# The largest-score search is issued in the first attention's block, and its first query products leave VectorE

### Which function is being tuned?

```python
iq = (hidden_states @ idx_wq_w).reshape(b, s, 16, 128)
ik = hidden_states @ idx_wk_w
idx_scores = einsum('bqn,bnqk->bqk', iw, relu(einsum('bqnd,bkd->bnqk', iq, ik))) * 128 ** -0.5
_, topk_idx = lax.top_k(where(causal, idx_scores, -inf), 128)
mask = topk_mask & causal
q = (rmsnorm(x @ q_a_w) @ q_b_w)              # 32 heads, 128 plain and 64 rotated features
q_pe = rope_interleaved(q_pe, pos)            # x0*cos - x1*sin, x1*cos + x0*sin
scores = (q_nope @ k_nope + q_pe @ k_pe) * 192 ** -0.5
attn = softmax(where(mask, scores, -inf)) @ v  @ o_w
```

### Which lines change?

`TopK.vector` holds the search, and VectorE now runs it in `attention0`, at the head of the first group; between its second and third round VectorE does its share of splitting the first group's weights. The tables and the first group's weights are loaded in the indexer's block (`Opening`). The first group's 8 query products are made without VectorE: ScalarE copies the whole 128 x 512 product out of PSUM, TensorE swaps the rows by a matmul with a permutation matrix, ScalarE copies the swapped rows, and GpSimd does both multiplications, the addition and the low part (`first_queries`). TensorE waits for the finished mask ahead of the first scores. The search's buffers share a region with `lt_pj` and the attention's `oh` and `ol`, so that they live on into `attention0`. The other 7 groups are as before. Core of the diff:

```diff
@@ VectorE, attention0
+                    if first:
+                        topk.vector(dve, lambda r: weights() if r == 1 else None)
+                    else:
+                        weights()
-                    for k in range(NQ):
+                    for k in range(0 if first else NQ):
@@ SyncE: in indexer, after the loads of its heads
+                opening.sync(sp)
@@ GpSimd, attention0
+                def first_queries():
+                    def low(k):
+                        h, toks = k // 2, slice(k % 2 * HALF, (k % 2 + 1) * HALF)
+                        pool.wait_ge(q_hi, k + 1)
+                        pool.wait_ge(q_full, k + 3)
+                        nc.gpsimd.tensor_tensor(ql[:, h, toks], qf[:, k % 2, :], f32(qh[:, h, toks]), ALU.subtract
+                                                ).then_inc(q_lo, 1)
+                    for k in range(NQ):
+                        par = k % 2
+                        pool.wait_ge(q_plain, k + 1)
+                        if k >= 2:
+                            pool.wait_ge(q_lo, k + 1)
+                        nc.gpsimd.tensor_tensor(halves(vc[pe_rows, par, :]), halves(qf[pe_rows, par, :]), wide(cosq),
+                                                ALU.mult).then_inc(q_cos, 1)
+                        pool.wait_ge(q_cos, k + 1)
+                        if k:
+                            low(k - 1)
+                            pool.wait_ge(q_lo, k + 2)
+                        pool.wait_ge(q_swap, k + 1)
+                        nc.gpsimd.tensor_tensor(halves(sw[pe_rows, par, :]), halves(sw[pe_rows, par, :]), wide(sinq),
+                                                ALU.mult).then_inc(q_sin, 1)
+                        pool.wait_ge(q_sin, k + 1)
+                        nc.gpsimd.tensor_tensor(qf[pe_rows, par, :], vc[pe_rows, par, :], sw[pe_rows, par, :], ALU.add
+                                                ).then_inc(q_full, 1)
+                    low(NQ - 1)
@@ TensorE, attention0
+                    def permute(k):
+                        pe.wait_ge(q_plain, k + 1)
+                        if k:
+                            pe.wait_ge(q_swap, k)
+                        pe.matmul(swapped_bank, swap[:, :], qf[:, k % 2, :], start=True, stop=True).then_inc(permuted, 1)
...
                         passes(pe, slot((k + 2) % 4), pairs).then_inc(q_prod, 1)
+                        if first and k:
+                            permute(k - 1)
...
+                    if first:
+                        pe.wait_ge(topk.compared, 2)
                     scores(g, 0)
@@ ScalarE, attention0
+                    def swapped(k):
+                        act.wait_ge(permuted, k + 1)
+                        act.wait_ge(q_full, k + 1)
+                        nc.scalar.activation(sw[pe_rows, k % 2, :], swapped_bank[pe_rows, :], ACT.Copy).then_inc(q_swap, 1)
+                    for k in range(NQ if first else 0):
+                        act.wait_ge(q_prod, k + 2)
+                        act.wait_ge(q_lo, k + 1)
+                        nc.scalar.activation(qf[:, k % 2, :], slot((k + 2) % 4), ACT.Copy, scale=scales[:, 0:1]
+                                             ).then_inc(q_plain, 1)
+                        if k:
+                            swapped(k - 1)
+                            q_high(k - 1)
+                    if first:
+                        swapped(NQ - 1)
```

More of the change, by code:

```diff
@@ L124, in at_least, with __init__, place @@
         eng.wait_ge(sem, value)
+class Region:
+    def __init__(self, c, ctx, words, name="region"):
+        self.c = c
+        self.base = -(-c.nc.sbuf_base // 32) * 32
+        ctx.enter_context(c.nc.sbuf_tensor(name, [P, words], F32))
+    def place(self, name, word, shape, dtype=F32):
+        return self.c.nc.alloc_sbuf_tensor_at(name, shape, dtype, offset=self.base + 4 * word)
 class Norm:
@@ L607, in _ @@
                 sums(TT - 1)
[L610 to L619, removed]
 class Chunks:
@@ L828, in _, with latents @@
                         ahead.norm.sums(dve, t)
-def latents(c, norm):
+def latents(c, norm, spare):
     nc = c.nc
@@ L842, in latents @@
         wh, wl = sb("wh", [P, KT, PROJ], F32R), sb("wl", [P, KT, PROJ], F32R)
-        pj, junk, ss = sb("pj", [P, TT, PROJ]), sb("junk", [P, Q_RANK]), sb("ss", [P, 2, TT])
+        pj, junk, ss = spare.place("lt_pj", 0, [P, TT, PROJ]), sb("junk", [P, Q_RANK]), sb("ss", [P, 2, TT])
         qw, kw, cos, sin = sb("qw", [P, Q_RANK]), sb("kw", [P, KV_RANK]), sb("cos", [P, 2, ROPE]), sb("sin", [P, 2, ROPE])
@@ L985, in _, with __init__, vector @@
                 nc.vector.tensor_tensor(c.VL[:, :, :], c.V[:, :, :], f32(c.VH[:, :, :]), ALU.subtract).then_inc(v_hi, 1)
-def indexer(c):
+class TopK:
+    ROUNDS = TOPK // 8
+    def __init__(self, c, ctx, spare):
+        self.c = c
+        self.same, self.score, self.work = (spare.place(f"ix_{n}", at, [P, B, S]) for n, at in
+                                            (("same", 0), ("score", 2 * T), ("work", 3 * T)))
+        self.max8 = ctx.enter_context(c.nc.sbuf_tensor("ix_max8", [P, B, 8], F32))
+        sem = lambda n: c.sem(f"ix_{n}")
+        self.base, self.masked, self.found, self.replaced, self.compared = (sem("base"), sem("masked"), sem("found"),
+                                                                            sem("replaced"), sem("same"))
+    def vector(self, dve, between):
+        c, nc = self.c, self.c.nc
+        score, work, same, max8 = self.score, self.work, self.same, self.max8
+        dve.wait_ge(self.base, 1)
+        nc.vector.tensor_copy(score[:, :, :], work[:, :, :]).then_inc(self.base, 1)
+        dve.wait_ge(self.base, 2)
+        for r in range(self.ROUNDS):
+            for b in range(B):
+                if r:
+                    dve.wait_ge(self.replaced, (r - 1) * B + b + 1)
+                nc.vector.max(max8[:, b, :], work[:, b, :]).then_inc(self.found, 1)
+            for b in range(B):
+                dve.wait_ge(self.found, r * B + b + 1)
+                nc.vector.match_replace(work[:, b, :], max8[:, b, :], work[:, b, :], 10 * NEG).then_inc(self.replaced, 1)
+            between(r)
+        dve.wait_ge(self.replaced, self.ROUNDS * B)
+        nc.vector.tensor_tensor(same[:, :, :], score[:, :, :], work[:, :, :], ALU.is_equal).then_inc(self.compared, 1)
+        dve.wait_ge(self.compared, 1)
+        dve.wait_ge(self.masked, 2)
+        nc.vector.tensor_scalar(c.mask[:, :, 1, :], same[:, :, :], NEG, None, ALU.mult).then_inc(self.compared, 1)
@@ new lines, with __init__, load, sync @@
+class Opening:
+    def __init__(self, c, ctx):
+        self.c = c
+        sb = lambda n, s: ctx.enter_context(c.nc.sbuf_tensor(f"a0_{n}", s, F32))
+        self.raw, self.cosq, self.sinq = sb("raw", [P, R0]), sb("cosq", [P, S]), sb("sinq", [P, S])
+        self.tables, self.loaded = c.sem("a0_tables"), c.sem("a0_loaded")
+    def load(self, sp, g):
+        sp.dma_start(self.raw[:, :], self.c.ins["group0"][g:g + 1, :, :].rearrange("o p n -> (o p) n")
+                     ).then_inc(self.loaded, 16)
+    def sync(self, sp):
+        sp.dma_start(self.cosq[64:128, :], self.c.ins["query_cos"]).then_inc(self.tables, 16)
+        sp.dma_start(self.sinq[64:128, :], self.c.ins["query_sin"]).then_inc(self.tables, 16)
+        self.load(sp, 0)
@@ L994, in indexer @@
+def indexer(c, topk, opening):
     nc = c.nc
@@ L1001, in indexer @@
         relu = sb("relu", [P, 2, B, S])
-        score, work, same = sb("score", [P, B, S]), sb("work", [P, B, S]), sb("same", [P, B, S])
-        max8 = sb("max8", [P, B, 8])
+        score, work, base, masked = topk.score, topk.work, topk.base, topk.masked
         loaded = [sem("loaded0"), sem("loaded1")]
@@ L1007, in indexer @@
         scored, relued, summed = sem("scored"), sem("relu"), sem("summed")
-        base, masked, found, replaced, compared = sem("base"), sem("masked"), sem("found"), sem("replaced"), sem("same")
         beside = Beside(c.dequant, 0, lambda k: k % c.dequant.STEPS % 3 == 0, 0, (7, 6, 7))
@@ L1188, in _, with attention0 @@
                 adds(IDX_H - 1, 1)
[L1190 to L1210, removed]
+def attention0(c, topk, opening, spare):
     nc = c.nc
@@ L1224, in attention0 @@
         sem = lambda n: c.sem(f"a0_{n}")
-        raw = sb("raw", [P, R0])
+        raw, cosq, sinq = opening.raw, opening.cosq, opening.sinq
         o = 0
@@ L1240, in attention0 @@
         qf, vc, sw = sb("qf", [P, 2, HALF]), sb("vc", [P, 2, HALF]), sb("sw", [P, 2, HALF])
-        cosq, sinq = sb("cosq", [P, S]), sb("sinq", [P, S])
+        swap, scales = sb("swap", [P, P]), sb("scales", [P, 1])
         qh, ql = sb("qh", [P, G0, T], F32R), sb("ql", [P, G0, T], F32R)
@@ L1245, in attention0 @@
         p0h, p0l, p1 = sb("p0h", [P, 2, 2, S], F32R), sb("p0l", [P, 2, 2, S], F32R), sb("p1", [P, 2, 2, P])
-        oh, ol = sb("oh", [P, NPR, T], F32R), sb("ol", [P, NPR, T], F32R)
```

(84 more changed lines are left out.)

### What did one profiled run look like?

How to read it: one execution, slowest core, us unless ns; L and a number is a source line. 1 busy time by engine, 2 the same in 40 slices (tenths; PEclk the granted TensorE clock), 3 DMA queues, 4 the chain that set the end, 5 groups by cost and what they waited for, 6 DMA issues and landing times. The chain is left out here.

```text
span 2671.2 us, 38512 instructions
## 1 busy us (share of the span) xinstructions
PE 2373.8 (89%) x13546; PEld 1970.9 (74%) x13578; DVE 1565.7 (59%) x3018; ACT 1205.3 (45%) x2497; POOL 860.4 (32%) x959
## 2 busy tenths in 40 slices
PE   5589439988898986899799999999999999998998
PEld 3456227766676665688689898988888898987786
DVE  6566866676666765633366666566666666666421
ACT  1345126666565663322355454545454554543311
POOL 0022035355443542003053534434352525321000
PEclk8799769999999998899899999999999999999999
DMA  4022010111101100301101000010101010002200
GB/s 152 21 80 67 20 65 5 56 48 49 51 21 52 52 17 32 109 22 33 40 9 40 10 30 19 1 40 9 40 9 40 9 40 9 9 9 59 72 0 32
DMA packets 64046, 98.68 MB, mean 37 GB/s; under 512 B 6778, under 2 KB 35194, under 8 KB 62330
## 3 DMA queue, kind: packets, MB, share of 16 engines
q1 hardware_dynamic: 54074, 78.50, 9.0%
q10 hardware_dynamic: 9792, 17.83, 2.1%
HBM read 84.51 MB, written 15.99 MB: 38 GB/s over the span
## 5 line engine op out<-in xcount | busy, mean ns | idle before, releaser
L1957 POOL TENSOR_SCALAR a_prob<-a_prob,a_rec 128x768 f32<-128x768 f32 x256 | 233.8, 913 | 587.0 <-DVE a_rec L2226 587.0
L2121 ACT ACTIVATE a_ph<-psum 128x768 fp32r<-128x768 f32 x256 | 208.0, 812 | 429.6 <-PE psum L1998 429.6
L2231 DVE TENSOR_TENSOR a_pl<-psum,a_ph 128x768 fp32r<-128x768 f32 x256 | 244.9, 957 | 116.4 <-ACT a_ph L2121 116.1
L2220 DVE TENSOR_REDUCE a_nmax<-psum 128x1 f32<-128x768 f32 x256 | 244.3, 954 | 54.7 <-PE psum L87 53.6
L87 PE MATMUL psum<-a_ph,a_vh 128*128 128x256 f32 x768 | 234.7, 306 | 10.4 <-DVE a_ol L2237 9.3
L2114 ACT ACTIVATE a_prob<-psum,a_nmax 128x768 f32<-128x768 f32 x256 | 230.0, 898 | 17.6 <-DVE a_nmax L2220 16.4
L87 PE MATMUL psum<-a_pl,a_vh 128*128 128x256 f32 x768 | 216.7, 282 | 0.0
L87 PE MATMUL psum<-a_ph,a_vl 128*128 128x256 f32 x768 | 216.7, 282 | 0.0
L1998 PE MATMUL psum<-ident,a_prob 128*128 128x128 f32 x1536 | 211.3, 274 | 5.4 <-DVE a_pl L2231 2.8
L1998 PEld LDWEIGHTS psum<-ident,a_prob 128*128 128x128 f32 x1536 | 178.6, 140 | 23.1 <-issue 10.5
L87 PE MATMUL psum<-a_kh,a_qh 128*128 128x384 f32 x512 | 173.6, 339 | 1.4 <-DVE a_ql L2245 1.4
(11 more groups left out here) (280 smaller groups left out, 6593.9 us busy)
## 6 DMA issues: line engine op xcount, KB each, us to landing
a_raw<-in_group SPq DMA_DIRECT2D x8, 2048.0 KB, 8.2
a_raw<-in_group SPq DMA_DIRECT2D x8, 1536.0 KB, 7.4
g_wl<-dequantised SPq DMA_DIRECT2D x22, 512.0 KB, 3.6
dq_v<-in_nf ACTq DMA_DIRECT2D x35, 256.0 KB, 2.7
dequantised<-dq_turned ACTq DMA_DIRECT2D x33, 256.0 KB, 2.1
a_raw_o<-in_wo SPq DMA_DIRECT2D x16, 512.0 KB, 3.7
ix_raw<-in_idx_wq SPq DMA_DIRECT2D x16, 256.0 KB, 2.7
g_wl<-dequantised SPq DMA_DIRECT2D x44, 48.0 KB, 2.2
```

What stands on the lines that cost most here:

```text
L1957: nc.gpsimd.tensor_scalar(prob[:, v % 2, :], prob[:, v % 2, :], rec[:, v % 2:v % 2 + 1], 1.0, ALU.mult, ALU.mult).then_inc(normed, 1)
L2121: nc.scalar.activation(key_tiles(ph[:, (v // 2) % 2, :, (v % 2) * P:(v % 2 + 1) * P]), turned_banks, ACT.Copy).then_inc(pt_hi, 1)
L2220: nc.vector.tensor_reduce(nmax[:, s:s + 1], c.psum[:, 2 * s:2 * s + 2, 0:HK], mybir.AxisListType.XY, ALU.max, negate=True).then_inc(maxed, 1)
L2231: nc.vector.tensor_tensor(key_tiles(pl[:, m, :, cols]), turned_banks, f32(key_tiles(ph[:, m, :, cols])), ALU.subtract).then_inc(pt_lo, 1)
```

### How long did it take before?

| | |
|---|---|
| time, median of 3 | 2672.5 us |
| the profiled execution: time, span | 2672.99 us, 2671.2 us |
| TensorE matmul busy over the span | 2373.8 us (89%) |
| VectorE, ScalarE, GpSimd busy | 1565.7, 1205.3, 860.4 us |
| slice 5 of 40 (267 to 334 us): tenths busy PE, DVE, ACT, POOL | 4, 8, 4, 2 |
| granted TensorE clock, mean of the span | 0.955 |

### What was predicted before the run?

One engine at a time bounds the stretch before the first softmax; afterwards GpSimd does, at 6.7 us a product. Saving 30 to 31 us there gives 2672.5 - 30.5 = 2642 us, range 2632 to 2654.

### What happened to the run time?

The kernel now needs 1.2% less time.

The changed kernel takes 2641.51 us (median; 2640.86 to 2644.26), against 2673.26 us of the kernel before in the same sessions: a ratio of 0.9884, 95% interval 0.9867 to 0.9901. That is 31.8 us less.

What follows compares the result with a forecast made beforehand.

Steps and rivals of the forecast that it cites:

- What hides behind the search: Ahead of the first softmax: loads, weight products and query products leave the serial path beside the search, saving 30 to 31 us.
- GpSimd as the bottleneck: First group's query products: four 1.3 us operations plus 1.5 us idle, 6.7 us each, 54 in all, last addition near 364.
- the collision: GpSimd beside VectorE: uncertain whether they slow one another; an addition beside a VectorE subtraction took 1.61 us instead of 1.29.
- The search is off the path: VectorE's search in the first group: lengthened by 1.7 us, it ends near 350 us and hides entirely.
- The rival, that both engines slow one another: SBUF competition doubles search and GpSimd times from 310 us; first scores near 400 or later, about 2680 us; slower: 0.04.

### Why was the prediction right, and two small terms that it left out?

The kernel was forecast at 2642 us and took 2641.5, which is closer than single executions agree (2640.9 to 2644.3). The main cause of the 31.8 us is that VectorE's search, 46.2 us of `max` and `match_replace`, now runs beside the loads, the weight products and the query products that all have to precede the first softmax. With the products held back until the search was over, and all else as changed, the kernel took 2680.6 us, 39 more than with the overlap and 7 more than before the change.

**What hides behind the search.** The forecast said that 30 to 31 us go, as the stretch ahead of the softmax is serial and adds to the end one for one. The stretch from the first `max` to the last high part of the queries shrank from 95.3 to 63.4 us. Its parts, added one after another: loads issued earlier, 8.5 us (2660.6 us in all, a median lower than this part explains by some 5 us that were not traced); search moved beside weight products and splits, 9.9 us more (2654.1 us); query products off VectorE, 13.5 us more (2641.5 us). Entering the attention's block before the search costs 1.1 us of it again. The start of the last weight-block reduction in the indexer (`dq_amax`), before and after the change:

```profile
294.13 0.68 DVE L455 TENSOR_REDUCE dq_amax<-dq_v 128x8 f32<-128x512 f32 x1
...
296.62 0.68 DVE L467 TENSOR_REDUCE dq_amax<-dq_v 128x8 f32<-128x512 f32 x1
```

From there to the first `max` it is 6.9 us (296.6 to 303.5) instead of 5.8 (294.1 to 300.0). With the loads early and the search left in the indexer's block it was 5.9 (297.2 to 303.1), so it is the block crossing that costs. It was not in the forecast. The gain at the last high part, counted from this reduction, is 30.8 us, within the 30 to 31 of the forecast.

**GpSimd as the bottleneck.** Forecast: four operations of 1.3 us and 1.5 us idle, 6.7 us a product and 54 for eight, because its inputs pass through two copies of ScalarE. Measured: 1.27 us and 1.54 us, 6.75 us a product. The last addition was forecast near 364 us and ended at 366.9, and that is no error of the turn. The search started 3.5 us later than before: 2.5 us because the block ahead of it came later in this execution, and 1.1 by the block crossing. The early loads, which are issued in that block, do not explain the 2.5: in the other five changed kernels that were profiled, all with the same loads, this reduction starts anywhere from 293.7 to 297.2 us. The whole chain on GpSimd, from 314.6 to 366.9 us, took 52.4 us instead of 54, as its first and last turns are short, and in spite of 1.3 us lost by a collision (below); so the short turns make up for the collision here. A third product buffer, with ScalarE's copy of the swapped rows one place earlier, took out the idle time and brought the turn to 5.3 us and the kernel to 2628.5 us. This shows that the turn sets the end.

**The search is off the path.** Forecast: it ends near 350 us and hides entirely. It ended at 355.0 us with its mask, 3.5 us of that by the late start and 1.4 by the collision below, and the softmax began at 370.9. With 2 of its 16 rounds the kernel took 2640.7 us, within 1 us of the 16.

**The rival, that both engines slow one another.** From the first `max` to the comparison at its end, weight splits included, the search took 48.1 us beside a busy GpSimd, and 48.1 us with GpSimd idle, when the products were held back. GpSimd's turn was 6.75 us with the search and 6.72 without. Only the last two instructions of the search collide. The timeline of the changed kernel there:

```profile
351.01 1.27 POOL L1361 TENSOR_TENSOR a_sw<-a_sw,a_sinq 64x512 f32<-64x512 f32 x1 [1.54 <-ACT a_sw L1580]
...
351.66 1.70 DVE L1019 TENSOR_TENSOR ix_same<-ix_score,ix_work 128x1024 f32<-128x1024 f32 x1
352.36 2.12 POOL L1364 TENSOR_TENSOR a_qf<-a_vc,a_sw 64x512 f32<-64x512 f32 x1
353.39 1.64 DVE L1022 TENSOR_SCALAR mask<-ix_same 128x1024 bf16<-128x1024 f32 x1
354.44 1.71 POOL L1354 TENSOR_TENSOR a_vc<-a_qf,a_cosq 64x512 f32<-64x512 f32 x1
```

The comparison of two SBUF tensors (L1019, 1.23 us before) starts while GpSimd multiplies until 352.28 us, and takes 1.70; GpSimd's addition then takes 2.12 instead of 1.27, until 354.48; the mask's multiplication (L1022, 0.69 before) takes 1.64 and ends at 355.03; GpSimd's next takes 1.71. Each one lasts, to some 0.15 us, as if it began when the other engine's had ended. The Trainium skill, "SBUF — State Buffer", section "Who interferes with whom", states that VectorE contends with a GpSimd instruction that reads SBUF only with two SBUF inputs or in a two-port mode, that one input outside such a mode doesn't, and that the shared ports are an exclusive lock. The trace agrees: nothing lost over 46.2 us of `max` and `match_replace`, and turns taken at the comparison. That the mask's multiplication is in a two-port mode fits its 0.69 us for 1024 elements, against the comparison's 1.23, but no run here isolates it. The forecast had named the collision only as an uncertainty, from an addition that took 1.61 us instead of 1.29 before the change; it cost the chain 1.3 us.

**The sum against the span.** The first exponential before the change was:

```profile
399.00 0.37 ACT L1507 ACTIVATE a_prob<-psum,a_nmax 128x128 f32<-128x128 f32 x1 [0.92 <-DVE a_nmax L1623]
```

There the profiled execution of the changed kernel is 28.1 us ahead (370.86 for 399.00), not 31; the span is 30.9 us shorter. The difference is not the change's. Of the profiled pair, the changed one came 2.5 us late to the search (296.6 us instead of 294.1, above), and the one before lost as much later, where its granted clock dropped. The attention's seventh group before:

```profile
core 0: us, PE busy (x) PEld busy (x) DVE busy (x) ACT busy (x) POOL busy (x), PEclk, DMA share, GB/s
...
853.00:905.00 52.00, 44.76 (x216) 32.05 (x216) 35.31 (x66) 26.43 (x47) 25.39 (x18) 0.93 0.14 47
```

and a stretch of the same length from the same place of the program after:

```profile
825.00:877.00 52.00, 44.20 (x228) 30.55 (x229) 37.45 (x71) 28.37 (x56) 25.35 (x18) 1.00 0.16 56
```

The clock was granted at 0.93 of full speed, on average, in the first and at full speed, 2.4 GHz, in the second; the program is the same there, and in its 52 us the first gets through less of it. Before the change it was 87.9 us from the sixth group's first high part to the seventh's, instead of the 85.4 between its neighbours. Steps of 2 to 3 us on either side come and go between executions, so the median of the runs is to be compared, and a stage by its own stretch.

**The price of moving work to a slower engine.** The Trainium skill, "GPSIMD Engine Reference", section "Engine selection", says to keep elementwise work of two inputs on VectorE, as GpSimd is about twice as slow. The trace agrees on the ratio: the low part of 128 x 512 takes GpSimd 1.27 us, and took VectorE 0.69 us alone. The first to the last high part, seven products, takes 47.0 us (319.95 to 366.95) where it took 22.7 (372.56 to 395.23). It paid all the same, because VectorE had 46 us of other work. Run after the search it does not pay. With loads early and weight products beside the search in both, the stretch is 105.6 us with the products on GpSimd and 76.9 with them on VectorE, 28.7 more; some 4 us of this are TensorE's first product, which was held back too. Against the kernel before, that is the 10.3 us more, as the early loads and the hidden weight products give 18.4 back.

### What carries over to other kernels?

When one engine works alone for tens of microseconds, look for what comes after it and doesn't need its result, and price the overlap as the longer of the two chains, not as their busy time: here a chain twice as slow (47.0 us for 22.7) still gained 13.5 us. Then look for the idle gap in the new bottleneck's turn: a wait of 1.4 to 1.5 us for ScalarE's two copies, seven times over, was worth 9.1 us, where the whole change had taken 31.9 off the same stretch. Before moving work to GpSimd, list which of VectorE's instructions beside it read two SBUF tensors, or write a scaled copy of one as the mask's multiplication does: those took turns with GpSimd here, `max` and `match_replace` did not.

### What did the runs show of the hardware?

- `max` and `match_replace` on 128 x 256 keep their pace beside a GpSimd that is busy 27.1 of 40.4 us: the 64 `max` start from 303.5 to 349.6 us, and from 303.2 to 349.3 with GpSimd idle. The pace tells this and not the recorded duration of one instruction, whose median was 408 ns in the first case and 430 in the second.
- A VectorE `tensor_scalar` from SBUF to bf16, one input only, does collide with GpSimd: 0.69 us alone, 1.64 beside it.
- The permutation of one 128 x 512 product by TensorE took 1.02 us for the first two products and 2.05 us from the third one on. Two stretches of the changed kernel that hold one each show why, the granted clock having gone from 2.4 to 1.2 GHz; in between TensorE had waited 4.37 us for GpSimd's and ScalarE's turn:

```profile
core 0: us, PE busy (x) PEld busy (x) DVE busy (x) ACT busy (x) POOL busy (x), PEclk, DMA share, GB/s
315.40:316.60 1.20, 1.20 (x5) 0.63 (x5) 1.20 (x8) 0.74 (x2) 0.45 (x1) 1.00 0.03 7
324.00:326.10 2.10, 2.07 (x3) 1.06 (x4) 2.10 (x11) 0.00 (x0) 1.99 (x2) 0.50 0.00 0
```

  It cost nothing, as it ran while GpSimd was busy.
